# The last attention's scores: the first side on two halves of the systolic array, the second side in products of 224 columns, and fewer clearings of semaphores

**Profiler page.** How to read it: one execution, slowest core, us unless ns; L and a number is a source line. 1 busy time by engine, 2 the same in 40 slices (tenths; PEclk the granted TensorE clock), 3 DMA queues, 4 the chain that set the end, 5 groups by cost and what they waited for, 6 DMA issues and landing times. The chain is left out here.

```text
span 475.8 us, 9047 instructions; the slowest of 8 cores (471.2 to 475.8 us)
## 1 busy us (share of the span) xinstructions
PE 441.0 (93%) x3069; PEld 290.3 (61%) x3069; DVE 322.2 (68%) x703; ACT 256.1 (54%) x512; POOL 183.4 (39%) x340
## 2 busy tenths in 40 slices
PE   8699978999999979987779999999999999997896
PEld 7366655899999868987645333333333333334896
DVE  5577946999999726733595777777677676764542
ACT  4889922334444425644354677777576555552331
POOL 1074400777777612420365796322222222230400
PEclk9889999999999999998777999999999999999899
DMA  7860002333100009638140006761050000000800
GB/s 130 284 174 9 0 34 76 114 115 96 59 3 1 0 1 267 160 77 173 45 107 0 1 10 148 158 150 41 1 131 1 2 1 1 1 2 0 265 2 11
DMA packets 20807, 33.94 MB, mean 71 GB/s; under 512 B 4985, under 2 KB 12590, under 8 KB 20762
## 3 DMA queue, kind: packets, MB, share of 16 engines
q1 hardware_dynamic: 20362, 32.53, 26.0%
q0 software_dynamic: 400, 0.84, 0.9%
HBM read 20.63 MB, written 0.11 MB: 44 GB/s over the span
## 5 line engine op out<-in xcount | busy, mean ns | idle before, releaser
L2152 DVE TENSOR_TENSOR cross_top<-cross_a_ps,cross_top 125x448 bf16<-125x448 f32 x154 | 88.9, 620 | 47.0 <-PE cross_a_ps L1831 47.0
L2026 ACT ACTIVATE cross_p<-cross_s_ps 125x896 f32<-125x896 f32 x96 | 87.5, 913 | 47.8 <-PE cross_s_ps L1882 47.7
L1539 POOL TENSOR_TENSOR cross_ring<-cross_ring,cross_shift 125x224 f32<-125x224 f32 x87 | 63.8, 768 | 28.7 <-ACT cross_shift L1513 16.7
L2094 POOL COPY cross_v<-all_v 125x64 f32<-125x64 f32 x96 | 22.6, 239 | 106.0 <-PE cross_o_ps L1902 104.5
L1481 PE MATMUL cross_o_ps<-cross_ctx_n,cross_ring 125*112 125x129 f32 x384 | 57.1, 276 | 0.7 <-ACT cross_ring L1524 0.6
L1902 PE MATMUL cross_o_ps<-cross_p,cross_v 125*20 125x224 f32 x768 | 55.3, 359 | 1.0 <-ACT cross_p L2026 1.0
L1481 PEld LDWEIGHTS cross_o_ps<-cross_ctx_n,cross_ring 125*112 125x112 f32 x384 | 52.2, 176 | 3.7 <-ACT cross_ring L1524 1.4
L1831 PE MATMUL cross_a_ps<-cross_s_y,keys_k_y 128*128 128x448 bf16 x186 | 52.5, 361 | 1.7 <-DVE cross_top L2152 0.9
L1882 PE MATMUL cross_s_ps<-cross_s_x,all_k_both 128*128 128x448 bf16 x192 | 53.4, 360 | 0.0
L1446 PE MATMUL cross_s_ps<-cross_q,context_ctx_t 128*125 128x224 f32 x192 | 51.5, 358 | 1.5 <-PEq L31 1.5
L1882 PE MATMUL cross_s_ps<-cross_s_y,keys_k_y 128*128 128x448 bf16 x192 | 52.4, 355 | 0.0
(11 more groups left out here) (365 smaller groups left out, 756.3 us busy)
## 6 DMA issues: line engine op xcount, KB each, us to landing
experts_w<-in_L_ffn_W SPq DMA_DIRECT2D x8, 512.0 KB, 11.3
cross_ctx_n<-in_ctx_n SPq DMA_DIRECT2D x4, 750.0 KB
all_k_both<-keys_k_hi SPq DMA_DIRECT2D x32, 93.8 KB
all_k_both<-keys_k_mid SPq DMA_DIRECT2D x32, 93.8 KB
cross_mask<-in_mask SPq DMA_DIRECT2D x4, 656.2 KB
keys_k_y<-all_hidden SPq DMA_DIRECT2D x4, 656.2 KB
context_ctx_t<-in_ctx_t SPq DMA_DIRECT2D x3, 750.0 KB, 10.5
experts_gu<-in_L_ffn_gate_up_w SPq DMA_DIRECT2D x4, 512.0 KB
```

The costliest lines, as they stand in the source:

```text
L1539: nc.gpsimd.tensor_tensor(ring[:, m % RING, :], ring[:, m % RING, :], shift[m // KT % 2][:, :], ALU.add).then_inc(shifted_p, 1)
L2026: nc.scalar.activation(p[m % NP][:, :, :], s_ps[0:KP, 2 * (m % 2):2 * (m % 2) + 2, 0:GQ], ACT.Exp)\
L2094: nc.gpsimd.tensor_copy(v_1[:, m % NV, :, 0:DH].rearrange("p (k h) c -> p k h c", k=2), keys.v[:, b, 2 * t:2 * t + 2, 32 * g:32 * g + 32] ...
L2152: nc.vector.tensor_tensor(top[n % 2][:, k, :], bank, top[n % 2][:, k, :], ALU.max)\
```

**Timings so far.**

- time, median of 3 runs: 478.05 us (477.24 to 479.55)
- time of the profiled execution: 477.58 us
- its span, slowest core: 475.8 us
- PE busy: 441.0 us (93%)
- DVE busy: 322.2 us (68%)
- ACT busy: 256.1 us (54%)
- POOL busy: 183.4 us (39%)
- granted TensorE clock of that core, mean: 0.967
- spans of the eight cores: 471.2 to 475.8 us

**Task.**

```python
def _L1_xattn_ref(q, k, v, Wqkv, bqkv, Wo, bo, key_padding_mask, attn_mask, n_heads):
    ...
    scores = jnp.einsum('bqhd,bkhd->bhqk', qp, kp) / np.sqrt(dh).astype(qp.dtype)
    mask = key_padding_mask[:, None, None, :] | attn_mask[None, None, :, :]
    scores = jnp.where(mask, NEG, scores)
    attn = jax.nn.softmax(scores, axis=-1)
    y = jnp.einsum('bhqk,bkhd->bqhd', attn, vp)
    y = y.reshape(Bq, T1, Dm)
    return y @ Wo + bo
...
x = x + _L1_xattn_ref(_layernorm(x, axis=-1), ctx_1024, ctx_1024, L1_xattn_Wqkv, L1_xattn_bqkv, L1_xattn_Wo, L1_xattn_bo, mask_BxS2_bk0, mask_SxS2_bk1, 32)
x = x + _L1_ffn_ref(_layernorm(x, axis=-1), ...)
```

**Change tried.** Side x's rows are laid out anew: a head's 4 features with 4 terms each are 16 neighbouring rows, so that heads 0 to 3 of a group lie in rows 0 to 63 and heads 4 to 7 in rows 64 to 127. `s_x` then has 4 slots of heads in place of 8. `pass_b` multiplies each half of the rows with 224 columns into a PSUM bank of its own, two key tiles side by side in a bank; side y is added in four products of 224 columns in place of two of 448. The product reads the exponential in the new order. The queries are computed in two layouts (`w_x`, `w_y`), and the preparation of their terms is spread anew over DVE, ScalarE and GpSimd. The regions of keys, gru, the last attention and the last experts give their semaphores to the outermost region, which clears them at the end.

```diff
-    def __init__(self, nc, name):
+    def __init__(self, nc, name, outer=None):
         self.nc, self.name, self.ctx, self.sems = nc, name, ExitStack(), []
+        self.outer = outer
 
     def __enter__(self):
         self.ctx.__enter__()
@@ -38,8 +39,9 @@
         return self.ctx.enter_context(self.nc.psum_tensor(f"{self.name}_{name}_ps", shape, dt))
 
     def sem(self, name):
-        self.sems.append(self.nc.alloc_semaphore(f"{self.name}_{name}"))
-        return self.sems[-1]
+        owner = self.outer or self
+        owner.sems.append(self.nc.alloc_semaphore(f"{self.name}_{name}"))
+        return owner.sems[-1]
...
-        for first, part in ((0, keys.hi), (32, keys.hi), (64, keys.mid), (96, keys.mid)):
+        for term, part in enumerate((keys.hi, keys.hi, keys.mid, keys.mid)):
             for g in range(G):
-                sp.dma_start(self.k_x[b % 2][first:first + 32, g, 0:S2], part[32 * g:32 * g + 32, b, :])\
+                sp.dma_start(self.k_x[b % 2][term:128:4, g, 0:S2], part[32 * g:32 * g + 32, b, :])\
...
-        w_rep, bias_q = r.sb("w_rep", [D, G, 4, 32]), r.sb("bias_q", [D, G])
+        w_x, w_y = r.sb("w_x", [D, G, 32, 4]), r.sb("w_y", [D, G, 2, 32])
+        bias_x, bias_y, x_rows = r.sb("bias_x", [D, G]), r.sb("bias_y", [D, G]), r.sb("x_rows", [128, HT + 2])
...
-        s_x = [r.sb(f"s_x{i}", [128, G, HG, S], BF16) for i in range(2)]
+        s_x = [r.sb(f"s_x{i}", [128, G, HT, S], BF16) for i in range(2)]
...
-        q_ps = (s_ps[:, 0, :], s_ps[:, 1, :], o_ps[:, :], den_ps[:, :])
+        qx_ps = [bank[:, at:at + NTOK] for bank in (s_ps[:, 1, :], o_ps) for at in (0, NTOK)]
+        qy_ps = [s_ps[64:128, 0, 0:NTOK], den_ps[64:128, 0:NTOK], den_ps[64:128, NTOK:2 * NTOK], s_ps[64:128, 0, 0:NTOK]]
...
+                def query_y(g):
+                    if g == G - 1:
+                        pe.wait_ge(qy_live, 1)
+                    nc.tensor.matmul(qy_ps[g], w_y[:, g, :, :].rearrange("p k c -> p (k c)"), xn[:, :],
+                                     start=True, stop=True).then_inc(qy_ready, 1)
+
+                def query_x(g):
+                    nc.tensor.matmul(qx_ps[g], w_x[:, g, :, :].rearrange("p c k -> p (c k)"), xn[:, :],
+                                     start=True, stop=True).then_inc(qx_ready, 1)
+
+                query_y(0)
+                pe.wait_ge(ready, 2)
+                query_x(0)
+                query_x(1)
...
-                        pe.wait_ge(prep_x, HG * (b + 1))
+                        pe.wait_ge(prep_x, HT * (b + 1))
 
                     if m >= 2:
                         pe.wait_ge(exped, m - 1)
                     elif m == 1:
                         pe.wait_ge(maxed, 2 * ST)
-                    for side, keys_side, queries in ((0, k_x, s_x), (1, k_y, s_y)):
-                        if side == 1 and t == 0:
-                            pe.wait_ge(shift_laid, n + 1)
-                        for k in range(2):
-                            at = KP * (2 * t + k)
-                            mm = nc.tensor.matmul(s_ps[:, 2 * (m % 2) + k, 0:GQ],
-                                                  keys_side[b % len(keys_side)][:, g, at:at + KL],
-                                                  queries[b % len(queries)][:, g, :, :].rearrange("p h s -> p (h s)"),
-                                                  start=(side == 0), stop=(side == 1))
+                    for k in range(2):
+                        at, cols = KP * (2 * t + k), slice(HT * S * k, HT * S * k + HT * S)
+                        for half in range(2):
+                            rows = slice(64 * half, 64 * half + 64)
+                            nc.tensor.matmul(s_ps[:, 2 * (m % 2) + half, cols], k_x[b % 2][rows, g, at:at + KL],
+                                             s_x[b % 2][rows, g, :, :].rearrange("p h s -> p (h s)"),
+                                             start=(k == 0), stop=False)
+                    if t == 0:
+                        pe.wait_ge(shift_laid, n + 1)
+                    for k in range(2):
+                        at, cols = KP * (2 * t + k), slice(HT * S * k, HT * S * k + HT * S)
+                        for half in range(2):
+                            mm = nc.tensor.matmul(s_ps[:, 2 * (m % 2) + half, cols], k_y[b % 3][:, g, at:at + KL],
+                                                  s_y[b % 3][:, g, HT * half:HT * half + HT, :]
+                                                  .rearrange("p h s -> p (h s)"), start=False, stop=(k == 1))
                     mm.then_inc(scores, 1)
...
-                        half = HT * S * (j % 2)
+                        at = HT * S * (j // 2)
                         mm = nc.tensor.matmul(o_ps[32 * j:32 * j + (DH + 1) * HT, 0:HT * S],
                                               v_1[:, m % NV, HT * j:HT * j + HT, :].rearrange("p h c -> p (h c)"),
-                                              p[m % NP][:, j // 2, half:half + HT * S], start=(t == 0), stop=(t == ST - 1))
+                                              p[m % NP][:, j % 2, at:at + HT * S], start=(t == 0), stop=(t == ST - 1))
...
                     if i < 0:
+                        if i == -ST:
+                            query_x(2)
+                            query_x(3)
                         if i == 1 - ST:
-                            query(G - 1)
-                        if i == 2 - ST:
-                            pe.wait_ge(q_left, 1)
-                        if i >= 2 - ST:
+                            for g in range(1, G):
+                                query_y(g)
+                        if i == 3 - ST:
+                            pe.wait_ge(qy_live, G)
+                        if i >= 3 - ST:
                             norm.keep_clock(s_ps[:, 0, :], 2)
...
+                act.wait_ge(rows_in, 16)
                 for g in range(G):
-                    act.wait_ge(q_live, g + 1)
-                    nc.scalar.activation(q_1[:, g, :], q_rest[:, g, :], ACT.Copy).then_inc(q_high, 1)
+                    act.wait_ge(qx_live, g + 1)
+                    nc.scalar.activation(q_1[:, g, :], q_rest[:, g, :], ACT.Copy, scale=x_rows[:, HT:HT + 1])\
+                        .then_inc(q_high, 1)
                 for n, (a, b) in enumerate(HALVES):
-                    act.wait_ge(q_left, b)
-                    nc.scalar.activation(q_2[32:64, a:b, :], q_rest[32:64, a:b, :], ACT.Copy).then_inc(q_mid, 1)
-                    for k in (0, 96):
-                        nc.scalar.activation(q_x[k:k + 32, a:b, :], q_rest[k:k + 32, a:b, :], ACT.Copy).then_inc(q_ends, 1)
+                    act.wait_ge(q_left, n + 1)
+                    nc.scalar.activation(q_2[:, a:b, :], q_rest[:, a:b, :], ACT.Copy, scale=x_rows[:, HT + 1:HT + 2])\
+                        .then_inc(q_mid, 1)
...
-                act.wait_ge(q_ends, 4)
                 act.wait_ge(q_low, 2)
-                act.wait_ge(q_put, 2)
-                for h in range(HG):
+                for h in range(HT):
                     prepare_x(0, h)
...
+                for n, (a, b) in enumerate(HALVES):
+                    pool.wait_ge(q_high, b)
+                    nc.gpsimd.tensor_tensor(q_rest[:, a:b, :], q_rest[:, a:b, :], q_1[:, a:b, :], ALU.subtract)\
+                        .then_inc(q_left, 1)
                 for n, (a, b) in enumerate(HALVES):
                     pool.wait_ge(q_mid, n + 1)
-                    nc.gpsimd.tensor_tensor(q_x[32:64, a:b, :], q_rest[32:64, a:b, :], q_2[32:64, a:b, :],
-                                            ALU.subtract).then_inc(q_low, 1)
+                    nc.gpsimd.tensor_tensor(q_x[:, a:b, :], q_rest[:, a:b, :], q_2[:, a:b, :], ALU.subtract)\
+                        .then_inc(q_low, 1)
                 pool.wait_ge(q_low, 2)
-                nc.gpsimd.tensor_copy(q_y[64:128, :, :], q_1[64:128, :, :]).then_inc(q_put, 1)
-                other(2)
-                other(3)
+                for g in range(1, G):
+                    other(g)
                 pool.wait_ge(other_rows, G - 1)
...
-                def live_query(g):
-                    dve.wait_ge(q_ready, g + 1)
-                    nc.vector.scalar_tensor_tensor(out=q_rest[:, g, :], in0=q_ps[g][:, 0:NTOK],
-                                                   scalar=bias_q[:, g:g + 1], in1=live_half[:, :],
-                                                   op0=ALU.add, op1=ALU.mult).then_inc(q_live, 1)
+                def live_x(g):
+                    dve.wait_ge(qx_ready, g // 2 * 2 + 2)
+                    nc.vector.scalar_tensor_tensor(out=q_rest[:, g, :], in0=qx_ps[g], scalar=bias_x[:, g:g + 1],
+                                                   in1=live_half[:, :], op0=ALU.add, op1=ALU.mult).then_inc(qx_live, 1)
+
+                def live_y(g):
+                    dve.wait_ge(qy_ready, (1, 3, 3, 4)[g])
+                    nc.vector.scalar_tensor_tensor(out=q_y[64:128, g, :], in0=qy_ps[g], scalar=bias_y[64:128, g:g + 1],
```

(99 more changed lines are left out.)

17 lines of the change are left out of this document (7 added, 10 removed).

**Outcome.** Faster: a run takes 1.1% less time than it did.

| | before | after |
|---|---|---|
| time, median of 9 runs each, on the same chips | 479.55 us | 474.53 us |
| ratio of after to before, 95% interval | | 0.9893 (0.9865 to 0.9921) |
| the profiled execution: time | 477.58 us | 474.53 us |
| its span, slowest core | 475.8 us | 472.7 us |

The kernel became faster by 1.1%, about 5.1 us (3.8 to 6.5 us by the interval). The forecast was 13 us. Runs in which one die ran at a lower clock than the other, two of the nine of after here, are left out of every ratio.

What follows compares the result with a forecast made beforehand. The prediction took TensorE to bound the last attention and subtracted 10.5 us for its 96 steps and 2.5 us for the clearings from 478 us, giving 465 us, range 457 to 474.

Steps and rivals of the forecast that it cites:

- Direction: Whole kernel: predicted faster by over 0.5%, chance 0.89; within 0.5%, chance 0.07; slower, chance 0.04.
- limit: Last attention: TensorE is the limit, and the other engines can follow whatever it loses per step.
- the steps: Last attention, 96 steps: each loses 0.19 us at best, about nothing at worst, 0.11 likeliest; 10.5 us in all.
- the clearings: Three regions and the keys' no longer clear semaphores with a barrier each: estimated 2 to 2.5 us for all four.
- the preparation: Preparation of the queries, last attention: work changes hands between engines, costing 0.5 us at most.
- The saving on the columns: First side of each step: two halves running together need 448 column times, 0.19 us for 0.38.
- weight loads behind short products and changes of shape: First side: part of the loads and the change from halves to whole array may show; side about 0.26 us.
- VectorE's maxima set the end of the preparation: Queries' preparation: the maxima on DVE set its end and are as many as before; 0.5 us at most.

**Why the prediction was wrong.**

The kernel became 5.1 us faster, where 13 us were forecast. Direction and limit were right. The forecast took off 10.5 us for the steps and 2.5 for the clearings, and gave the preparation 0.5 us at most and no term in the sum. All three were off to the same side: by 4.0 us in the steps, the term that missed most in size, by 1.3 in the clearings, and by 2.7 in the preparation, where the mechanism was wrong; 0.7 us that nobody forecast came back ahead of it.

**What sets the time of the attention's steps.** It was said that TensorE alone limits the 96 steps, so that all it loses is gained. That held: it stays busy for 50 of 50 us in the middle of the stage, at full clock, and the step fell in the steady stretches from 1.75 to 1.67 us on every core.

**The step's gain: forecast 0.11 us, measured 0.076.** The saving on the columns was right: the two halves of the array start together, and the first side streams 0.19 us less. But the array now changes its shape three times a step (four column groups, two halves, whole) in place of twice, and a change costs 0.108 us: with the same products ordered so that the shape changes twice more, the step took 1.89 us in place of 1.67. Short products cost next to nothing: with the first side in products of 224 columns on all rows the step took 1.76 us, beside 1.75 with products of 448. So 0.19 - 0.11 - 0.01 leaves about the 0.076 us measured. The forecast had named weight loads behind short products and changes of shape together and set 0.08 us for both; the change alone is more. Over the whole stretch, 96 steps and the turns between, the gain was 6.5 us by the medians of the cores (5.9 against those that ran it wholly at full clock), in place of 10.5; the steps in which the maxima are turned gained 0.06 to 0.07 us. The Trainium skill, TensorEngine Tiling (Array Packing), Key Properties, says that a change of tiling mode drains TensorE; the trace agrees so far: the first weight load behind the halves began 0.19 us after the start of the last pair, whose columns take 0.09, while loads of an unchanged shape began 0.09 us ahead of their product. Whether the 0.108 us is the drain or the load behind it, no run here separates.

**The preparation: forecast 0.5 us at most, measured 2.7 us longer.** Here a mechanism of the prediction failed, and not only a size. It said that VectorE's maxima set the end of the preparation and are as many as before. But the order on TensorE around them had changed. The last y side of the queries lies in the bank that the clock-keeping products write, so these wait for VectorE to read it, and the next tile of the maximum pass waits behind them. TensorE stood idle for 3.75 us and VectorE for 1.69. The idle time then cost a second time: the granted clock fell from 2.4 to 1.2 GHz a few us later, on all eight cores, and the next products ran at half rate (a pair of the maximum pass took 0.95 us there and 0.54 at full clock). With clock-keeping products put into that stall the clock stayed up and the preparation took 13.7 us in place of 15.15; with the stall taken away as well, 12.9 us (before the change: 12.45, and 12.0 to 12.1 on the cores that kept full clock). So 1.4 us were the clock, 0.8 the stall, and a rest of 0.5 to 0.8 us beside the cores at full clock stays open; the additional query products and the work moved to GpSimd are candidates. With the wait moved but no products put in its place, five of eight cores still fell to 1.2 GHz there, and the two slowest needed 15.5 and 15.7 us. With both mended the ratio to the kernel before was 0.984 (0.981 to 0.987) in place of 0.989 (0.987 to 0.992); the intervals just touch, and the preparation's own time on all eight cores is the firmer evidence. The clock was no new cost altogether: before the change six of eight cores fell too, but near the end of the preparation, and the slowest core already took 14.2 us for it. The Trainium skill, TensorE: Matmul & The Clock Gate, What's actually happening, says that activity is what releases TensorE's clock and that the throttled state is the default; the trace agrees, with a granted clock of 0.50 behind 4 us in which TensorE was busy for 0.53, and of 1.00 where products filled them.

**The clearings: forecast 2 to 2.5 us, measured 1.2.** With the clearings alone put back, 0.53 and 1.14 us came back ahead of and behind the attention, and 0.46 us left the end of the span. The forecast went by the whole 2.16 us of TensorE's idle time ahead of the last stage; 1.04 us of it are not the clearings' and stay, and one large clearing at the end costs a part again. What was not in the forecast: the first product of the maximum pass starts 0.7 us earlier (0.5 us in most of the other profiles of the changed kernel). About 0.45 us of it is the y side of the queries, which goes from VectorE to VectorE without a copy on ScalarE in between: from the first query product to the maximum pass it was 3.02 us and is 2.57 (core 3 of both). No run isolates it.

**The main cause of the outcome.** The gain is the halves' (6.5 us, shown by the run with the first side on all rows in the same short products: 180.0 us for the 96 steps against 173.3 with the halves, 1.76 us a step against 1.67), plus 1.9 us from clearings and the earlier start; against it stand 2.7 us lost in the preparation. 6.5 + 1.2 + 0.7 - 2.7 = 5.7 us, beside the 5.1 us measured (3.8 to 6.5).

**What to carry to other kernels.**

Count the changes of array shape in a loop before splitting a product into halves: here 0.19 us of columns bought one change of 0.108 us, and an order with two more changes made the kernel slower than before. Where products that only keep the clock up share a bank with data that another engine still reads, they become a wait ahead of real work; give them a bank of their own. And after every reordering of a preparation look for new idle time on TensorE: here it was paid once as a wait, and again at half clock.

**What the runs showed of the hardware.**

- Two products on rows 0 to 63 and 64 to 127, into two banks, start 3 ns apart and run together; a change between them and products on all rows costs 0.108 us beyond the columns, and products of 224 columns with a full weight load each follow one another every 0.095 us if the shape stays.
- In one profile the granted clock was 0.81 for 13 to 15 us of one stage on all cores, a level that none of the seven other profiles has; it cost 2.3 us there, so that the cores' spans differ by 3.5 us in the median where the other stages had gained 5.7.
